# Fewer row gathers, phi sent later, text normalisation on two engines, and a new order in an early-fusion transformer

## What was changed

The coarsest level's two gathers go: its table `x2` is loaded plainly, DVE makes a one-hot matrix from the indices, and TensorE picks the rows by four products into PSUM. The text group's inverse deviation is made by a ScalarE root, and a reciprocal and one Newton step on DVE, in place of GpSimd's power. Phi's inverse norm is made by one GpSimd power in place of a ScalarE root and five small DVE steps. The load of phi waits for the second half's gathers in place of the first half's. The filler products go. The bias of the fused projection gets its own semaphore, and the steps of the first attention get another order.

```diff
-HOLD = (3, 14, 3)
...
+        ("gather", 1, 0, 8), ("stats0", 0), ("onehot",), ("wa_high",), ("root0", 0), ("inverse0", 0), ("split_wa",),
+        ("pick", 2), ("norm0", 0), ("bias0",), ("rows", 2), ("turn0", 0), ("gather", 0, 0, 22), ("rows_turn", 2),
+        ("turn0_h", 0), ("merge",), ("rows_out", 2), ("rows", 1), ("turn0_l", 0), ("rows_turn", 1), ("merge_out",),
+        ("bias_out",), ("level", 2), ("rows_out", 1), ("v", 0), ("level_out", 2), ("fold", 2), ("v_out", 0),
+        ("qkv", 0, 0), ("fold_out", 2), ("qkv", 0, 1), ("qkv_out", 0, 0), ("qkv", 0, 2), ("qkv_out", 0, 1),
+        ("level", 1), ("keys_out", 0), ("level_out", 1), ("pair", 1, 2, 2), ("fold", 1), ("regroup", 0, 0),
+        ("mask", 1, 2, 2), ("fold_out", 1), ("pair", 3, 2, 2), ("blend", 0, 0), ("mask", 3, 2, 2), ("blend", 1, 1),
+        ("pair", 0, 2, 2), ("blend_out", 0, 0), ("mix", 3, 2, 0), ("regroup", 0, 1), ("blend_out", 1, 1), ("fine", 0),
...
+        ("qkv", 2, 1), ("qkv_out", 2, 0), ("v", 2), ("gather", 0, 26, 32), ("qkv_out", 2, 1), ("norm0", 1),
+        ("mix", 2, 2, 0), ("v_out", 2), ("turn0", 1), ("mix_out", 2, 2, 0), ("qkv", 2, 2), ("turn0_h", 1),
+        ("join", 2, 2, 0), ("keys_out", 2), ("turn0_l", 1), ("pair", 2, 0, 0), ("regroup", 1, 0), ("qkv", 1, 0),
+        ("mask", 2, 0, 0), ("qkv", 1, 1), ("qkv_out", 1, 0), ("qkv", 1, 2), ("qkv_out", 1, 1), ("join_out", 2, 2, 0),
+        ("pair", 3, 0, 0), ("regroup", 1, 1), ("qkv_out", 1, 2), ("mask", 3, 0, 0), ("fine", 1), ("v", 1),
+        ("fine_out", 1), ("fuse", 0, 1), ("v_out", 1), ("mix", 3, 0, 0), ("fuse_out", 0, 1), ("pair", 0, 0, 0),
...
+        ("phi_root",), ("qkv", 3, 2), ("join_out", 2, 0, 0), ("v", 4), ("v_out", 3), ("qkv_out", 3, 2), ("qkv", 4, 1),
+        ("phi_factor",), ("qkv", 4, 2), ("qkv_out", 4, 1), ("pair", 0, 1, 2), ("v_out", 4), ("keys_out", 4),
+        ("phi_spread",), ("floor", 0, 1, 2), ("pair", 1, 1, 2), ("phi_norm",), ("mix", 0, 2, 1), ("floor", 1, 1, 2),
...
+        ("mix_out", 3, 2, 1), ("turn_l", 1, 0, 1), ("join", 3, 2, 1), ("mask", 2, 1, 1), ("logits", 0),
...
+        ("join_out", 3, 1, 0), ("join", 1, 0, 0), ("join_out", 1, 0, 0), ("stats", 1, 1), ("rstd", 1, 1),
+        ("norm", 1, 1)]
...
+            sp.dma_start(picks, idx2.partition_broadcast(P)).then_inc(picks_in, 16)
+            sp.dma_start(place_c, place).then_inc(picks_in, 16)
+            sp.dma_start(x2_s, chunked(x2)).then_inc(x2_in, 16)
...
             for k, n in enumerate((EARLY, GP - EARLY)):
-                sp.wait_ge(gathered[0][0][k], 16 * n)
+                sp.wait_ge(gathered[0][1][k], 16 * n)
             sp.dma_start(phi_t, phi_turned).then_inc(phi_t_in, 16)
...
+            def do_phi_root():
+
+                pool.wait_ge(cleared, 2)
+                pool.wait_ge(phi_ss, 1)
+                pool.tensor_tensor(nw[:, :], ss[:, :], mhalf[:, :], ALU.pow).then_inc(phi_root, 1)
...
-                act.activation(rt[:, :], ss[:, :], ACT.Sqrt).then_inc(phi_root, 1)
+            def do_root0(g):
+                t, first, end = GROUPS[g]
+                act.wait_ge(stats0_ready[g], 1)
+                act.activation(root[:, first:end, t], veps[:, first:end, t], ACT.Sqrt).then_inc(root0_ready[g], 1)
...
             def do_phi_factor():
                 dve.wait_ge(phi_root, 1)
-                link(dve.reciprocal(rt[:, :], rt[:, :]))
...
+                dve.scalar_tensor_tensor(out=phi_diag, in0=ident[:, :].unsqueeze(1).to_broadcast([P, KC, P]),
+                                         scalar=scale_c, in1=nw[:, :].unsqueeze(2).to_broadcast([P, KC, P]),
+                                         op0=ALU.mult, op1=ALU.mult).then_inc(phi_spread, 1)
+
+            def do_onehot():
+
+                dve.wait_ge(picks_in, 32)
+                for c in range(2):
+                    dve.tensor_scalar(onehot[:, c, :], picks, place_c[:, c:c + 1], None, ALU.is_equal
+                                      ).then_inc(onehot_ready, 1)
+
+            def do_inverse0(g):
+
+                t, first, end = GROUPS[g]
+                y, v = root[:, first:end, t], veps[:, first:end, t]
+                a, b = newton[:, 0, 0:end - first], newton[:, 1, 0:end - first]
+                dve.wait_ge(root0_ready[g], 1)
+                link(dve.reciprocal(y, y))
                 settle()
+                link(dve.scalar_tensor_tensor(out=a, in0=y, scalar=-0.5, in1=v, op0=ALU.mult, op1=ALU.mult))
                 settle()
+                link(dve.tensor_tensor(b, a, y, ALU.mult))
                 settle()
+                dve.scalar_tensor_tensor(out=rstd[:, first:end, t], in0=b, scalar=1.5, in1=y, op0=ALU.add, op1=ALU.mult
+                                         ).then_inc(rstd0_ready[g], 1)
...
+            def do_pick(n):
+
+                pe.wait_ge(x2_in, 16)
+                pe.wait_ge(onehot_ready, 2)
+                p = refill(pe, ("pick", n))
+                for j in range(2):
+                    for c in range(2):
+                        mm = pe.matmul(p[:, D * j:D * j + D], onehot[:, c, P * j:P * j + P], x2_s[:, c, :],
+                                       start=(c == 0), stop=(c == 1))
+                filled(mm, ("pick", n))
...
-            def hold(p, count):
-
-                for n in range(count):
-                    pe.matmul(p[:, 0:P], ones[:, :], ones[:, :], start=True, stop=True)
...
             def do_fine(v):
...
-                if v == 0:
-                    hold(p, HOLD[0])
```

More of the change, by code:

```diff
@@ L72, in steps @@
     attention = [
[L73 to L102, removed]
@@ new lines, in steps @@
+        ("mask", 1, 2, 2), ("fold_out", 1), ("pair", 3, 2, 2), ("blend", 0, 0), ("mask", 3, 2, 2), ("blend", 1, 1),
+        ("pair", 0, 2, 2), ("blend_out", 0, 0), ("mix", 3, 2, 0), ("regroup", 0, 1), ("blend_out", 1, 1), ("fine", 0),
+        ("mask", 0, 2, 2), ("mix_out", 3, 2, 0), ("blend", 1, 0), ("fine_out", 0), ("fuse", 1, 0),
+        ("blend_out", 1, 0), ("join", 3, 2, 0), ("fuse_out", 1, 0), ("mix", 0, 2, 0), ("stats0", 2), ("blend", 0, 1),
+        ("mix_out", 0, 2, 0), ("join", 0, 2, 0), ("blend_out", 0, 1), ("rstd0", 2), ("mix", 1, 2, 0),
@@ new lines, in steps @@
+        ("join_out", 0, 2, 0), ("join_out", 3, 2, 0), ("gather", 0, 22, 26), ("fuse", 0, 0), ("norm0", 2),
+        ("mix_out", 1, 2, 0), ("turn0", 2), ("fuse_out", 0, 0), ("join", 1, 2, 0), ("turn0_h", 2), ("stats0", 1),
+        ("pair", 2, 2, 2), ("turn0_l", 2), ("join_out", 1, 2, 0), ("qkv", 2, 0), ("mask", 2, 2, 2), ("rstd0", 1),
+        ("qkv", 2, 1), ("qkv_out", 2, 0), ("v", 2), ("gather", 0, 26, 32), ("qkv_out", 2, 1), ("norm0", 1),
+        ("mix", 2, 2, 0), ("v_out", 2), ("turn0", 1), ("mix_out", 2, 2, 0), ("qkv", 2, 2), ("turn0_h", 1),
@@ new lines, in steps @@
+        ("join", 2, 2, 0), ("keys_out", 2), ("turn0_l", 1), ("pair", 2, 0, 0), ("regroup", 1, 0), ("qkv", 1, 0),
+        ("mask", 2, 0, 0), ("qkv", 1, 1), ("qkv_out", 1, 0), ("qkv", 1, 2), ("qkv_out", 1, 1), ("join_out", 2, 2, 0),
+        ("pair", 3, 0, 0), ("regroup", 1, 1), ("qkv_out", 1, 2), ("mask", 3, 0, 0), ("fine", 1), ("v", 1),
+        ("fine_out", 1), ("fuse", 0, 1), ("v_out", 1), ("mix", 3, 0, 0), ("fuse_out", 0, 1), ("pair", 0, 0, 0),
+        ("stats0", 3), ("mix_out", 3, 0, 0), ("phi_squares",), ("pair", 0, 0, 2), ("mask", 0, 0, 0), ("rstd0", 3),
@@ new lines, in steps @@
+        ("join", 3, 0, 0), ("relu", 0, 0, 2), ("fuse", 1, 1), ("norm0", 3), ("mix", 2, 0, 0), ("fuse_out", 1, 1),
+        ("turn0", 3), ("mix_out", 2, 0, 0), ("join_out", 3, 0, 0), ("mix", 0, 0, 0), ("stats0", 4), ("turn0_h", 3),
+        ("pair", 1, 0, 2), ("mix_out", 0, 0, 0), ("turn0_l", 3), ("rstd0", 4), ("join", 0, 0, 0), ("relu", 1, 0, 2),
+        ("qkv", 3, 1), ("join_out", 0, 0, 0), ("norm0", 4), ("qkv", 3, 0), ("phi_sums",), ("turn0", 4),
+        ("qkv_out", 3, 0), ("v", 3), ("turn0_h", 4), ("qkv_out", 3, 1), ("join", 2, 0, 0), ("turn0_l", 4),
@@ new lines, in steps @@
+        ("phi_root",), ("qkv", 3, 2), ("join_out", 2, 0, 0), ("v", 4), ("v_out", 3), ("qkv_out", 3, 2), ("qkv", 4, 1),
+        ("phi_factor",), ("qkv", 4, 2), ("qkv_out", 4, 1), ("pair", 0, 1, 2), ("v_out", 4), ("keys_out", 4),
+        ("phi_spread",), ("floor", 0, 1, 2), ("pair", 1, 1, 2), ("phi_norm",), ("mix", 0, 2, 1), ("floor", 1, 1, 2),
+        ("phi_scale",), ("pair", 0, 1, 1), ("mix_out", 0, 2, 1), ("pair", 0, 0, 1), ("mask", 0, 1, 1),
+        ("mix", 1, 2, 1), ("relu", 0, 0, 1), ("pair", 1, 1, 1), ("mix_out", 1, 2, 1), ("phi_high",), ("mix", 0, 1, 0),
@@ new lines, in steps @@
+        ("mask", 1, 1, 1), ("join", 1, 2, 1), ("mix_out", 0, 1, 0), ("pair", 1, 0, 1), ("phi_low",),
+        ("join_out", 1, 2, 1), ("join", 0, 1, 0), ("relu", 1, 0, 1), ("join", 0, 2, 1), ("join_out", 0, 1, 0),
+        ("qkv", 4, 0), ("join_out", 0, 2, 1), ("stats", 1, 0), ("pair", 3, 0, 2), ("qkv_out", 4, 0),
+        ("pair", 3, 1, 2), ("relu", 3, 0, 2), ("rstd", 1, 0), ("mix", 1, 1, 0), ("relu", 3, 1, 2), ("norm", 1, 0),
```

(79 more changed lines are left out.)

18 lines of the change are left out of this document (1 added, 17 removed).

## The program it belongs to

```python
# tokenizer: three levels of patches (p = 1, 2, 4), their rows taken along a Hilbert curve
t = t[:, idx]                                  # row gather, one idx for each level
o = t.reshape(B, h * h // 16, 16 * p * p * 3) @ W.T + b
outs = [outs[0]] + [interp_linear(o, 256) for o in outs[1:]]
h_img = concatenate(outs, -1) @ Wf.T + bf      # 4 x 256 x 192
h = concatenate([h_img, txt], 1)               # 4 x 384 x 192
...
y = layernorm(h)                               # (h - mean) / sqrt(var + 1e-5)
h = h + relu_causal_attention(y @ W_attn + b_attn)   # 12 heads of 16
...
xn = layernorm(h)
logits = xn_unit @ (scale * phi / norm(phi, axis=0))  # 32 experts x 32 slots
d_w = softmax(logits over slots); c_w = softmax(logits over all)
h = h + combine(experts(slots(xn, d_w)), c_w)
# layer 2: decayed linear attention, ternary feed-forward
```

## The kernel as it stood

| what | value |
|---|---|
| median of three runs (lowest to highest) | 441.55 us (440.39 to 441.56) |
| profiled execution's own time | 441.93 us |
| its span | 439.8 us |
| TensorE busy | 412.8 us (94%) |
| DVE, ACT, POOL busy | 269.4, 206.7, 159.8 us |
| TensorE busy from 0 to 20, 20 to 40, 40 to 60, 60 to 80 us | 9.13, 19.02, 15.59, 19.20 us |
| share of the chain of waits on the line of the gathers (L629) | 6% |

### Profiler output for the unedited kernel

One profiled execution on the slowest core, in us unless ns is written; L12 is line 12 of the kernel. 1 busy time (PEld: TensorE's weight loads), 2 busy tenths in 40 slices (PEclk: granted clock), 3 DMA queues, 4 the chain that ended last, 5 costly groups with the idle time before them and its releaser, 6 DMA issues.

```text
span 439.8 us, 9820 instructions
## 1 busy us (share of the span) xinstructions
PE 412.8 (94%) x3683; PEld 349.7 (80%) x3683; DVE 269.4 (61%) x677; ACT 206.7 (47%) x479; POOL 159.8 (36%) x167
## 2 busy tenths in 40 slices
PE   1898979999998999999999999999999999999997
PEld 1676847888663655658999999999999999999996
DVE  4374769688858888773443326232344167799994
ACT  2431556466525353745535444445351014748681
POOL 6777765000447576760000000000000012368883
PEclk9999989999999999999999999999999999999999
DMA  7103812300000000073788787777750000000011
GB/s 195 20 7 78 255 21 67 154 4 3 1 1 1 1 1 0 5 284 121 280 307 297 247 294 245 293 251 297 245 195 0 1 0 1 1 1 1 1 56 54
DMA packets 13705, 47.15 MB, mean 107 GB/s; under 512 B 3984, under 2 KB 8256, under 8 KB 9568
## 3 DMA queue, kind: packets, MB, share of 16 engines
q1 hardware_dynamic: 12288, 45.97, 30.1%
q0 software_dynamic: 1376, 0.59, 1.0%
HBM read 45.38 MB, written 1.18 MB: 106 GB/s over the span
## 4 chain that ended last, share of the span: by engine, by line
PE 66%; DVE 13%; POOL 10%; issue 5%; ACT 3%; DMA 1%; POOLq 0%; DVEq 0%; ACTq 0%
PE ps L1622 16%; PE ps L1341 14%; PE ps L1606 10%; PE ps L1640 7%; PE ps L1612 6%; POOL g L629 6%; PE ps L1516 3%; PE ps L1535 3%; PE ps L1572 2%; DVE sm L1211 2%; ACT ex L838 1%; DVE xn L1104 1%; POOL dw L666 1%; DVE ex L1190 1%; PE ps L1460 1%
## 5 line engine op out<-in xcount | busy, mean ns | idle before, releaser
L1241 DVE TENSOR_TENSOR eok<-ps,eb_s 32x192 f32<-32x192 f32 (+1 forms) x128 | 45.2, 353 | 84.2 <-PE ps L1622 82.7
L868 ACT ACTIVATE hT<-ps,eb_s 128x128 f32<-128x128 f32 x192 | 53.0, 377 | 53.7 <-PE ps L1612 53.6
L1622 PE MATMUL ps<-ew,hT 128*128 128x192 f32 x384 | 70.7, 334 | 0.7 <-ACT hT L868 0.7
L1622 PEld LDWEIGHTS ps<-ew,hT 128*128 128x128 f32 x384 | 61.5, 190 | 4.6 <-ACT hT L868 0.9
L698 POOL MEMSET q_l<- 64x768 f32 x1 | 0.7, 733 | 143.7 <-DVE eok L1241 143.7
L1606 PE MATMUL ps<-slotsT,ew 128*128 128x128 f32 x384 | 48.4, 276 | 0.2 <-issue 0.2
L1606 PEld LDWEIGHTS ps<-slotsT,ew 128*128 128x128 f32 x384 | 46.8, 192 | 0.6 <-issue 0.4
L629 POOL DMA_INDIRECT g<-in_x,idx_s x42 | 41.5, 989 | 14.0 <-issue 12.1
L666 POOL TENSOR_TENSOR dw<-ex,sm 128x512 f32<-128x512 f32 x24 | 24.7, 1050 | 33.5 <-DVE sm L1213 33.5
L1640 PE MATMUL ps<-eok,cwT 128*128 128x192 f32 x192 | 31.9, 326 | 0.0
L1640 PEld LDWEIGHTS ps<-eok,cwT 128*128 128x128 f32 x192 | 31.2, 190 | 0.0
(11 more groups left out here) (223 smaller groups left out, 919.2 us busy)
## 6 DMA issues: line engine op xcount, KB each, us to landing
ew<-in_ew SPq DMA_DIRECT2D x32, 1152.0 KB, 5.1
phi_s<-in_phi SPq DMA_DIRECT2D x1, 1024.0 KB, 9.7
out_tokens<-y_out SPq DMA_DIRECT2D x3, 288.0 KB, 2.2
phi_work<-in_phi_turned SPq DMA_DIRECT2D x1, 768.0 KB, 4.3
eb_s<-in_eb SPq DMA_DIRECT2D x4, 192.0 KB
fw_s<-in_fw SPq DMA_DIRECT2D x1, 768.0 KB, 8.9
g<-in_x,idx_s POOLq DMA_INDIRECT x42, 2.4
wa_s<-in_wa SPq DMA_DIRECT2D x1, 576.0 KB, 5.3
```

The source lines that it names most:

```text
L868: inst = act.activation(hT[:, j % 2, P * m:P * m + P], ps[2 * (j % 2) + m // 3][:, P * (m % 3):P * (m % 3) + P], ACT.Gelu, bias=eb1_s[:, b ...
L1241: inst = dve.tensor_tensor(eok[NS * j:NS * j + NS, bass.ds(it, 1), b, :].rearrange("p k d -> p (k d)"), ps[4 + j % 2][NS * b:NS * b + NS, ...
L1622: mm = pe.matmul(ps[4 + e % 2][:, 0:D], hT[:, e % 2, P * m:P * m + P], ew2_s[e % RING][:, m, :], start=(m == 0), stop=(m == NC - 1))
```

## Expected

TensorE was taken to bound the kernel, with GpSimd's row gathers as the gate in the first 120 us. Gains of 0.5 us at the gate and some 2 us behind it summed to about 2.5 us; forecast 438.8 us, range 434.5 to 442.5.

## Timing with the edit

Change in run time: -0.5%.

The changed kernel takes 439.71 us (median of 20 runs, 437.33 to 444.09) against 441.55 us (20 runs, 440.38 to 444.66). The ratio is 0.995, with a 95% interval of 0.993 to 0.9971: faster by 2.2 us, 1.3 to 3.1 us. Runs over 1.5% longer than the fastest of their kernel (two of these 20, one of the six with fillers in the wait, three of the twelve with phi behind the first half) stand in the medians but not in the ratios, and without them these three medians are 439.02, 438.79 and 439.88 us. The 18 runs in the ratio spread over 5 us, and by TensorE's mean granted clock they form two groups: ten runs at 0.995 or more have a median of 438.15 us (437.33 to 440.2), eight at 0.992 or less one of 440.75 us (439.31 to 442.58). The profiled run is of the second kind: 440.74 us, span 438.8 us, clock 0.992.

What follows compares the result with a forecast made beforehand.

Steps and rivals of the forecast that it cites:

- GpSimd's queue of row gathers: First 120 us: gathers issued one after another are the gate; two dropped save 2.5 us, the text rows' power about 1.4 us.
- The sum: Whole change: 0.5 us net gain at the gate plus some 2 us of waits behind it, about 2.5 us.
- the gate would come 3.9 us sooner: Second half's transposes, waiting for the last gathers: start near 58.2 us instead of 62.08 us.
- Two terms: Gate: last gather issue ends near 55.8 us, and a gather lands about 2.1 us behind its issue.
- the fillers and the waits would not come back as gain: TensorE ahead of the gate: fillers and waits suggest 8 us, but TensorE then idles at the gate instead.
- moved work eats the lead at the gate down to 0.5 us: Gate: phi spread (3.68 us) and one value product (1.2 us) come later, about 1.5 us done ahead; net 0.5 us.
- the phi spread: TensorE products spreading phi's norm, done before the gate in the old order, later in the new: counted at 3.68 us.
- the waits behind the gate would shrink by some 2 us: Behind the gate: phi chain no longer stops TensorE, attention work fills the first softmax units; some 2 us less waiting.
- The way to slower: Text start: root's table load delays text some 4 us, picking products further, longer idle at gate; 443 us, slower chance 0.18.

## Afterwards

### Why the prediction was right

Forecast were 438.8 us, 2.7 us less than before; measured were 439.71 us, and 2.2 us less by the ratio (1.3 to 3.1). The main cause is the one the prediction named: GpSimd's queue of row gathers, of which two are gone. With two gathers put back into the changed kernel, into a tile that nobody reads, it took 442.14 us, a ratio to the kernel before of 1.0007 (0.9987 to 1.0028) in place of 0.995. Those two gathers are thus worth 2.5 us (1.2 to 3.8), which is also the time they hold the queue, and with them back all the rest of the change gains nothing. Putting the text rows' power back on GpSimd gave a ratio of 0.9992 (0.9974 to 1.001), worth 1.9 us (0.6 to 3.1), though not by a longer queue as far as its trace shows: the ninth gather was issued only 0.4 us later. On which path it costs time is open, and so is whether the two amounts add.

That the number came so close is in part luck. The sum put 0.5 us of gain at the gate (TensorE's transposes of the second half of the finest rows, which wait for the last gathers) and 2 us behind it. The two profiled runs, 1.2 us apart, show 1.4 us at the gate and a loss of 0.2 us behind it. The sum of 2.5 us would also give 439.05 us, not 438.8.

Point by point:

- That the gate would come 3.9 us sooner, at 58.2 us in place of 62.08: it came at 58.97 us, 3.1 us sooner. Two terms were off and partly cancel. The last gather's issue ended at 57.26 us, not near 55.8, since GpSimd's own vector work in the queue can wait: GpSimd idled 2.34 us for the variance of the first image rows, 0.43 us before the change. And the rows landed 1.3 us behind that end, not 2.1.
- That the fillers and the waits would not come back as gain: right. The kernel before without its fillers took 441.91 us, a ratio of 1.0017 (1.0003 to 1.0031). They stood in waits and delayed nothing.
- That moved work eats the lead at the gate down to 0.5 us: right in kind, wrong in size. The term that was mis-sized is the phi spread, counted at the 3.68 us that it took in the old trace. That was its length at a granted clock of 0.53, behind an idle wait of 3.27 us; moved to where TensorE is busy, at 1.00, it took 1.98 us. With it the work moved behind the gate is 1.98 us, and 1.2 us for a value product, less 1.5 us of scores and projections done ahead of it: 1.7 us, and the gain at the gate 3.1 - 1.7 = 1.4 us.
- That the waits behind the gate would shrink by some 2 us: wrong. From the second half's transposes to the first product of the soft mixture it was 56.2 us before (118.26 - 62.08) and 58.1 us after (117.02 - 58.97), 1.9 us more, of which the moved work explains 1.7. TensorE's waits in that stretch sum to 2.0 us before and 2.5 us after; they only changed their places. ScalarE waited for phi until 65.07 us with the rectified scores behind it, and near 115 us TensorE waited 0.81 us for a mask that stood behind the softmax sums in VectorE's order.
- The way to slower, a table load ahead of ScalarE's root that delays the text: the load is there (1.28 us on ScalarE at 9.15 us), and the text's transposes started 4.7 us later. The Trainium skill, in "ScalarE activation tables: per-element evaluation and per-set limits", section "What a function is on this engine", has two functions of different sets one load of 1283 ns apart; this trace agrees. That it did no harm at the gate is argued from the trace and no run shows it alone: between the text's transposes and its first projections, at 18.11 us and not at 12.82, TensorE folded the weights and transposed the coarse rows, work that it had done later before, and it still had to wait later for gathered rows.

What the prediction did not see is a loss inside the change. The copy of the first gathered rows was put ahead of the text's masks in VectorE's order, so VectorE waited 3.49 us for rows with a mask ready to be made, and TensorE idled 2.06 us behind it. In the profiled run the granted clock was then 0.68 on the mean from 30 to 40 us, part of it at the lower of the two levels, 1.2 and not 2.4 GHz, and the first half's transposes began at 38.38 us, though their rows had been copied at 35.6 us. From there the delay went on to GpSimd, whose idle 2.34 us ahead of the first image power held up the gathers behind it. With that copy moved behind the masks and nothing else changed the kernel took 438.13 us (four runs), ratio 0.9916 (0.9894 to 0.9937), with the second half's transposes at 56.81 us: some 1.5 us more of gain (0.2 to 2.8). With the same wait filled by products that nobody reads, the clock stayed at 1.00 in that stretch, GpSimd did not idle there and these transposes came at 56.93 us; its time, a ratio of 0.9935 (0.9912 to 0.9958), does not tell it from the changed kernel. So the order's cost is shown; that it comes by the low clock more than by the wait itself rests on single traces.

Whether phi is sent behind all rows makes no difference that these runs show: with phi sent behind the first half again the ratio was 0.9953 (0.9929 to 0.9977), against 0.995. It trades ScalarE's wait for phi against rows that land late among phi's bytes, where TensorE waited 3.45 us.

### What to carry to other kernels

Where a queue on another engine sets a gate, count every instruction in that queue, the vector work that waits in it too, and expect from the rest of a change only what can pass that gate. Take the length of work that is to move from a stretch at the same clock as the one that it moves to. When one engine serves two chains in order, a step that waits for a transfer belongs behind every step that is ready before it.

### What the hardware showed

The changed kernel's runs form two groups by TensorE's mean granted clock, with medians 2.6 us apart; that the clock makes this difference is not shown. In the profiles of the changed order the clock from 30 to 40 us went with TensorE's wait for the text's mask: it was 0.68 and 0.67 where the wait was 2.06 us and, with two gathers put back, 2.10 us. It was 1.00 where the wait was 0.51 us (the text's power back on GpSimd), gone (phi sent early, or the copy of rows moved) or filled. The wait's length alone does not settle what the clock does: with the copy of rows moved it held through a wait of 1.13 us and fell after a second of 1.31 us, to 0.83 from 40 to 50 us, while with the wait filled it stayed at 1.00 from 50 to 60 us, where TensorE waited 1.53 us.

A gather can be held up by VectorE. In the changed kernel the one issued at 11.68 us took 1.87 us, not 0.94, and ended 0.82 us behind this operation on VectorE:

```profile
11.38 1.35 DVE L1025 TENSOR_TENSOR wa_l<-wa_s,wa_h 128x1152 fp32r<-128x1152 f32 x1
```

In the profiles of all eight kernels the gather that was issued while this operation ran ended 0.81 or 0.82 us behind it. With the text's power back on GpSimd the operation ran here, and the gather issued at 10.50 us, 0.14 us ahead of its end, took 0.96 us:

```profile
9.29 1.35 DVE L1025 TENSOR_TENSOR wa_l<-wa_s,wa_h 128x1152 fp32r<-128x1152 f32 x1
```

The Trainium skill, in "SBUF — State Buffer", section "SBUF: two separate sides", says that VectorE, in an operation with two inputs in SBUF, and GpSimd, in one that reads SBUF, share a pair of ports as an exclusive lock, which the first to start holds for its whole instruction. The traces agree where VectorE starts first. They do not show the reverse: the gather issued at 9.25 us had begun 0.04 us ahead of VectorE's operation, and both took their usual time, 0.95 and 1.35 us.
